# Overlapping a dense projection stage with both neighbouring layers, splitting weights once, and a second probability buffer

### What is the reference?

```python
x = x + tanh(g_xattn[0]) * L0_xattn(layernorm(x), ctx, ctx, wq, wk, wv, wo, mask)   # 32 heads of 16, 8 groups
x = x + tanh(g_ffn[0]) * L0_ffn(layernorm(x), ...)                                   # dense + LoRA
# second layer: 16 heads of 96, 4 key/value groups; keys and values from context AND x
hidden = concatenate([ctx, layernorm(x)], axis=1)          # 1601 + 256 rows
q = layernorm(x) @ Wq.T;  k = hidden @ Wk.T;  v = hidden @ Wv.T
attn = softmax(q @ k.T / sqrt(96)); out = (attn @ v) @ Wo.T
x = x + tanh(g_xattn[1]) * out
x = x + tanh(g_ffn[1]) * L1_ffn(layernorm(x), ...)          # routed to one of 8 experts
```

### What was edited?

Products of the dense stage become steps (`KP`) of the two layers' orders: eight of them in the tail of layer one, the other 92 at the head of layer two, where the first group's projections (TX, K, Q, V), its maxima pieces S and the splits of Wq and Wo stand between them. They use four PSUM banks (2, 3, 4, 6) and not eight. Layer two's first weights and the first three context chunks are loaded during the last batch of layer one, and the first two chunks are split by GpSimd there (the SBUF layout is reordered so that they overlay what is dead by then). Wq and Wo are split by GpSimd once for each of 4 groups of weights, stored to HBM (WQD, WOD) and later loaded already split; before, each of 16 groups loaded and split its own. PT1 has two buffers. Loads for the next group's keys, values and projections move to the beginning of a group.

```diff
     def tail():                                   # layer one
         o.other(("copyout", B * G0 - 1))
+        o.dense(1)
         o.item(("DEN", B * G0 - 1))
+        o.dense(2)
         o.item(("Y", b, 0))
         o.item(("Y", b, 1))
...
+        o.other(("root", b, 1))
+        o.dense(2)
+        o.other(("xn", b, 1))
+        o.dense(1)
+        o.item(("TX", b, 1, 0))
+        o.item(("TX", b, 1, 1))
+        o.dense(1)
+        o.item(("AX", b))
+        o.dense(1)
...
     def start_up():                               # layer two
+        n = first + 2
+        for g in reversed(range(G1)):
+            put(n, ("wq_in", g), ("wo_in", g), ("wqh", g), ("wql", g), ("woh", g), ("wol", g))
+            put(n + 6, ("wq_out", g), ("wo_out", g))
+            n += 9
+        put(dense // B + 4, ("k", 0), ("var", 0, 0), ("root", 0, 0))
+        put(dense // B + 5, ("xn", 0, 0))
+        put(dense // B + 7, ("TX", 0, 0, 0))
+        put(dense // B + 8, ("TX", 0, 0, 1))
+        for step in (("K", 0), ("Q", 0, 0), ("Q", 0, 1), ("V", 0, 0), ("V", 0, 1)):
+            put(n, step)
+            n += 1
+        put(n, ("wq", 1))
+        while o.dense_done < dense:
+            for step in at.get(o.dense_done, []):
...
+            o.dense(1)
+            o.piece()
+        for step in (("ones",), ("v", 0)):
             o.other(step)
...
         if G + 1 < NG:                            # beside(G)
-            put(0, ("kv", G + 1))
...
-            put(n, ("K", G + 1))
-            put(n + 1, ("Q", G + 1, 0))
-            put(n + 3, ("Q", G + 1, 1))
+            put(0, ("k", G + 1), ("v", G + 1), ("K", G + 1), ("Q", G + 1, 0))
+            put(1, ("Q", G + 1, 1))
...
+        KBANK = (2, 3, 4, 6)
...
+                elif kind == "wq_in":             # SyncE
+                    g = step[1]
+                    if g < G1 - 1:
+                        sp.wait_ge(wq_stored, 32 * (G1 - 1 - g))
+                    sp.dma_start(WqF[:], ...).then_inc(wq_in, 16)
...
+                elif kind == "wo_out":
+                    g = step[1]
+                    sp.wait_ge(pool1_done, pools1["wol", g] + 1)
+                    for hl, w in enumerate((WoH, WoL)):
+                        sp.dma_start(WOD[g, hl], ...).then_inc(wo_stored, 16)
...
-                    if m >= 1:                    # ScalarE, exp
-                        ae.wait_ge(p1_lo, m)
-                    ae.activation(PT1[0:w, h * BANK:(h + 1) * BANK], PS[0:w, st_bank(2 * m + h), :],
+                    if m >= 2:
+                        ae.wait_ge(p1_lo, m - 1)
+                    ae.activation(PT1[0:w, m % 2, h * BANK:(h + 1) * BANK], PS[0:w, st_bank(2 * m + h), :],
```

More of the change, by code:

```diff
@@ L95, in part, with dense @@
             self.plan.append(step)
+    def dense(self, n):
+        for _ in range(n):
+            self.other(("KP", self.dense_done))
+            self.dense_done += 1
     def item(self, step):
@@ L210, in beside @@
                 put(n + 2 + 5 * i, ("V", b + 1, i))
-            put(n + 19, ("ctx", b + 2))
+            if b + 2 < B:
+                put(n + 19, ("ctx", b + 2))
             for g in range(G0):
                 put(max(n + 20, (g + 1) * NT), ("vx", b + 1, g))
+        else:
+            put(6, ("first_in",))
+            for i in range(8):
+                put(16 + 3 * i, ("first_split", i))
         return at
@@ L327, in piece, with second_layer @@
         return True
-def second_layer(B, G1, NT, NS, QT, KC):
+def second_layer(B, G1, NT, NS, QT, first, dense):
     o = Order1(B, G1, NT, NS)
+    o.dense_done = first
     NG = B * G1
@@ L354, in start_up, with put @@
     def start_up():
[L355 to L359, removed]
-            o.other(step)
[L361 to L370, removed]
+        at = {}
+        def put(n, *steps):
+            at.setdefault(n, []).extend(steps)
+        n = first + 2
[13 more added lines that the diff above has]
+            for step in at.get(o.dense_done, []):
+                if step[0] in RING:
+                    o.item(step)
+                else:
+                    o.other(step)
+            o.dense(1)
+            o.piece()
+        for step in (("ones",), ("v", 0)):
+            o.other(step)
         while o.closed == 0:
@@ L382, in beside @@
         if G + 1 < NG:
-            put(0, ("kv", G + 1))
[L384 to L387, removed]
-            put(n, ("K", G + 1))
-            put(n + 1, ("Q", G + 1, 0))
-            put(n + 3, ("Q", G + 1, 1))
+            put(0, ("k", G + 1), ("v", G + 1), ("K", G + 1), ("Q", G + 1, 0))
+            put(1, ("Q", G + 1, 1))
             if G + 2 < NG:
[L392 to L395, removed]
+                put(2, ("wq", G + 2))
         if G >= 1:
@@ L402, in beside @@
             put(4 + ROWS, ("wo", G))
[L403 to L409, removed]
         if g == 0 and b >= 1:
@@ L556, in flamingo_kernel @@
         C = sb("C", [P, KC, N0], F32, mA)
+        mU = ExitStack()
+        LAN = sb("LAN", [P, 4, D], F32, mU)
+        LB = sb("LB", [P, 4, D], F32, mU)
+        GE = sb("GE", [P, 4, TILES, RANK], F32, mU)
+        mU.close()
+        KS = sb("KS", [P, 3, N0 + N0 % 2], BF16, mA)
+        QS = sb("QS", [P, 3, HQ], BF16, mA)
+        VS = sb("VS", [P, len(KT0), P], F32, mA)
+        RS = sb("RS", [P, 2, BANK], F32, mA)
+        Wq = sb("Wq", [P, KC, D], F32, mA)
+        Wk = sb("Wk", [P, KC, P], F32, mA)
+        Wv = sb("Wv", [P, KC, P], F32, mA)
+        QX = sb("QX", [R0 + 2, G0, HQ], BF16, mA)
+        KX = sb("KX", [R0 + 2, G0, N0], BF16, mA)
         XN = sb("XN", [P, QT, D], F32, mA)
@@ L612, in flamingo_kernel @@
         mK = ExitStack()
+        CF, CL = both("CF", "CL", [P, 3, KC, 450], mK)
         CH = sb("CH", [P, 3, KC, 450], F32R, mK)
-        CF, CL = both("CF", "CL", [P, 3, KC, 450], mK)
         KO = sb("KO", [P, 6, 2, 450], F32R, mK)
         mK.close()
+        V1H = sb("V1H", [P, 2, len(KT0), D1 + 1], F32R, mB)
+        V1L = sb("V1L", [P, 2, len(KT0), D1], F32R, mB)
+        PT1 = sb("PT1", [P, 2, HQ], F32, mB)
+        PH1 = sb("PH1", [P, 2, HQ], F32R, mB)
+        PL1 = sb("PL1", [P, 2, HQ], F32R, mB)
+        OS1 = sb("OS1", [D1 + 1, HQ], F32, mB)
+        OSH = sb("OSH", [D1, HQ], F32R, mB)
+        OSL = sb("OSL", [D1, HQ], F32R, mB)
+        XNF = sb("XNF", [P, KC, Q], F32, mB)
+        WR = sb("WR", [P, KC, P + E1], F32, mB)
+        WB = sb("WB", [P, D], F32, mB)
+        WH = sb("WH", [P, QT, P], F32, mB)
+        WHT = sb("WHT", [P, Q], F32, mB)
         WqH = sb("WqH", [P, KC, J * D1], F32R, mB)
@@ L788, in flamingo_kernel, with kv_bank, bank1, used1 @@
         NPR = [sum(p[1] <= n for p in products) for n in range(len(chunks))]
+        opens = [i == 0 or products[i - 1][1] != products[i][1] for i in range(len(products))]
+        EARLY = 2
+        KBANK = (2, 3, 4, 6)
+        def kv_bank(i):
+            return KBANK[i % len(KBANK)]
+        order1 = second_layer(B, G1, T1, NS, QT, order.dense_done, len(products))
+        plan1, made1 = order1.plan, order1.made
+        lns1 = {step[1:]: n for n, step in enumerate(s for s in plan1 if s[0] == "var")}
+        his1 = {step: n for n, step in enumerate(s for s in plan1 if s[0] in ("V", "K", "Q")
+                                                 or s[0] == "TX" and s[2] == 0)}
+        pools1 = {step: n for n, step in enumerate(s for s in plan1 if s[0] in ("PH", "wqh", "wql", "woh", "wol",
+                                                                               "osh", "osl", "ones"))}
+        CW2 = CH1[0][1]
+        def bank1(step):
+            return FREE_BANKS1[order1.bank[step]]
+        def used1(step):
+            return order1.turn[step] + 1
         def st_bank(i):
@@ L840, in _, with load_chunk, dense_product, products_stored @@
             sp.dma_start(gcol[:], gate_rep).then_inc(loaded_gcol, 16)
+            def load_chunk(n):
+                b, c = chunks[n]
+                s, w = CHK[c]
+                if n >= 3:
+                    sp.wait_ge(kv_ready, NPR[n - 3])
+                sp.dma_start(CF[:, n % 3, :, 0:w], ctxT[b, :, s:s + w].rearrange("(c p) n -> p c n", p=P)
+                             ).then_inc(loaded_c[n % 3], 16)
+            def dense_product(i):
+                kind, n, b, c, at = products[i]
+                if opens[i] and 3 <= n + 2 < len(chunks):
+                    load_chunk(n + 2)
+                s, w = CHK[c]
+                sp.wait_ge(kv_lo, i + 1)
+                if kind == "K":
+                    skip = w - 449 if c == len(CHK) - 1 else 0
+                    sp.dma_start(KD[b, :, at * P:(at + 1) * P, s + skip:s + w].rearrange("h p n -> p h n"),
+                                 KO[:, i % 6, :, skip:w].bitcast(F32)).then_inc(kv_stored[i % 6], 16)
+                else:
+                    rows = min(P, w - at)
+                    sp.dma_start(VD[b, :, s + at:s + at + rows, :].rearrange("h p n -> p h n"),
```

(140 more changed lines are left out.)

301 lines of the change are left out of this document (136 added, 165 removed).

### What did one profiled run look like?

How to read it: one execution, slowest core, us unless ns; L and a number is a source line. 1 busy time by engine, 2 the same in 40 slices (tenths; PEclk the granted TensorE clock), 3 DMA queues, 4 the chain that set the end, 5 groups by cost and what they waited for, 6 DMA issues and landing times. The chain is left out here.

```text
span 2691.3 us, 37493 instructions
## 1 busy us (share of the span) xinstructions
PE 2502.6 (93%) x13544; PEld 1568.0 (58%) x13544; DVE 1605.1 (60%) x3621; ACT 914.7 (34%) x1284; POOL 640.8 (24%) x630
## 2 busy tenths in 40 slices
PE   7899999999999999889978998999999999999997
PEld 4334433453344333279975676777767666776765
DVE  5656776667665766133334666676655666556664
ACT  1444444444444445423322222222222322223221
POOL 3000000000000000000013555444545554453543
PEclk8899999999999999989988898999989999999998
DMA  5130300021001100056661122211222221222200
GB/s 159 39 100 5 93 15 1 4 60 49 1 1 39 24 1 2 0 188 246 241 211 47 51 61 49 61 41 51 49 61 56 53 69 30 54 49 61 57 12 20
DMA packets 136347, 162.36 MB, mean 60 GB/s; under 512 B 67799, under 2 KB 114399, under 8 KB 136163
## 3 DMA queue, kind: packets, MB, share of 16 engines
q1 hardware_dynamic: 134578, 150.14, 20.3%
q0 software_dynamic: 1584, 9.84, 1.1%
HBM read 102.10 MB, written 41.44 MB: 53 GB/s over the span
## 5 line engine op out<-in xcount | busy, mean ns | idle before, releaser
L1593 DVE CUSTOM_DVE_ANT_0 junk<-PS,mq 128x400 bf16<-128x400 f32 (+1 forms) x1024 | 557.7, 573 | 224.1 <-PE PS L1153 215.4
L1464 ACT ACTIVATE PT<-PS 128x1024 f32<-128x1024 f32 (+1 forms) x416 | 424.8, 1023 | 503.6 <-PE PS L1220 503.3
L1518 ACT ACTIVATE PT<-PS 128x512 f32<-128x512 f32 (+1 forms) x480 | 263.9, 595 | 796.9 <-DVE PL L1730 714.5
L1730 DVE TENSOR_TENSOR PL<-PT,PH 128x1024 fp32r<-128x1024 f32 (+1 forms) x240 | 318.1, 1326 | 259.3 <-POOL PH L1064 258.7
L1064 POOL CAST PH<-PT 128x1024 fp32r<-128x1024 f32 (+1 forms) x240 | 250.3, 1043 | 629.3 <-ACT PT L1518 556.8
L1153 PE MATMUL PS<-KX,QX 96*128 96x400 bf16 (+1 forms) x1024 | 329.3, 342 | 11.7 <-DVE RC L1617 6.4
L1219 PE MATMUL PS<-QX,KX 98*128 98x512 bf16 (+1 forms) x832 | 321.9, 387 | 7.2 <-DMA QX<-NMT 7.2
L1220 PE MATMUL PS<-mT,identb 128*128 128x512 bf16 (+1 forms) x832 | 320.6, 385 | 0.0
L1708 DVE TENSOR_REDUCE pm<-PS 128x1 f32<-128x466 f32 x512 | 300.6, 635 | 23.9 <-PE PS L1322 22.1
L1235 PE MATMUL PS<-PT,VX 128*32 128x256 f32 (+1 forms) x3328 | 269.5, 396 | 15.1 <-ACT OS L1471 8.1
L1322 PE MATMUL PS<-K1H,Q1H 96*128 96x466 f32 x512 | 209.3, 434 | 17.6 <-DVE pm L1708 8.2
(11 more groups left out here) (196 smaller groups left out, 3814.8 us busy)
## 6 DMA issues: line engine op xcount, KB each, us to landing
VD<-KO SPq DMA_DIRECT2D x48, 384.0 KB, 2.4
KD<-KO SPq DMA_DIRECT2D x36, 384.0 KB, 2.9
WqF<-in_wq SPq DMA_DIRECT2D x16, 768.0 KB, 4.7
WoF<-in_wo SPq DMA_DIRECT2D x16, 768.0 KB, 5.6
KX<-KS SPq DMA_DIRECT2D x192, 50.0 KB, 2.2
C<-in_ctxT POOLq DMA_DIRECT2D x3, 3202.0 KB, 14.3
K1H<-KD SPq DMA_DIRECT2D x16, 600.4 KB, 5.1
K1L<-KD SPq DMA_DIRECT2D x16, 600.4 KB, 7.0
```

The costliest lines, as they stand in the source:

```text
L1464: ae.activation(PT[0:w, m % 2, :], PS[0:w, 2 + 2 * (m % 2):4 + 2 * (m % 2), :].rearrange("p a n -> p (a n)"), ACT.Exp, scale=D0 ** -0.5).t ...
L1518: ae.activation(PT1[0:w, h * BANK:(h + 1) * BANK], PS[0:w, st_bank(2 * m + h), :], ACT.Exp, scale=D1 ** -0.5).then_inc(exp1_done, 1)
L1593: ve.tensor_tensor_reduce(junk[:, bank_of[step], 0:w], PS[:, bank(step), 0:w], mq[:, row % QT, s:s + w], 1.0, MASKED, ALU.add, ALU.max, pm ...
L1730: ve.tensor_tensor(PL1[0:w, m % 2, :], PT1[0:w, :], PH1[0:w, m % 2, :].bitcast(F32), ALU.subtract).then_inc(p1_lo, 1)
```

### How long did it take before?

| what | value |
|---|---|
| time, median of 3 runs | 2697.45 us (2694.77 to 2697.83) |
| profiled execution: time, span | 2693.11 us, 2691.3 us |
| busy: PE, DVE, ACT, POOL | 2502.6, 1605.1, 914.7, 640.8 us |
| 1200 to 1350 us (dense stage): PE busy, granted clock, DMA share | 50 of each 50 us, 1.00, 0.68 to 0.71 |
| 1372 to 1440 us (end of dense, start of layer two): PE busy | 13.07 of 24, 19.54 of 24, 15.29 of 20 us |
| the same stretches: granted clock | 0.83, 0.81, 0.55 |
| 1700 to 2600 us (layer two): PE busy, granted clock, DMA share | 838.25 of 900 us, 0.93, 0.21 |
| POOL busy 1500 to 2640 us: PH1; weight splits (WqH, WqL, WoH, WoL) | 232.7; 57.8, 60.6, 46.8, 71.2 us |
| ACT waiting for DVE's PL before writing PT1, 1500 to 2640 us | 670.5 us, 199 times |

### Did it help?

Change in run time: -6.4%.

The changed kernel takes 2523.22 us (median of 4 runs, 2521.66 to 2526.07); the kernel before took 2696.2 us beside it. The ratio is 0.9359, with a 95% interval of 0.9343 to 0.9376: 173 us off, where 84 were forecast. The profiled execution has a span of 2520.4 us.

A forecast was written before the change was run, and what follows sets the result against it. TensorE was taken to bound the kernel, so only its idle time and slow clock could be won. The terms summed as 20 + 26 + 48 - 10 = 84 us off, so 2613 us, range 2565 to 2660.

The forecast's parts named there:

- the term for layer two's groups: Layer two's groups: half of 67 us of TensorE waits won, plus 15 us for the clock, 48 us off.
- Half of the waits: Layer two's groups: half of 67 us won, from waits of 30.0 (PH), 21.4 (maximum) and 15.6 us (S).
- 15 us for the clock: Layer two's groups: 15 us more off for TensorE's granted clock of 0.93.
- 20 at the end of layer one: End of layer one: eight products fill TensorE's waits, 18 us of idle time and some 2 of slow matmuls off.
- 32 less 6 at the start of layer two: Start of layer two: 32 us off for 12.6 us idle, maxima between products and slow clock; 6 given back.
- a loss of 6 us: Start of layer two: 6 us given back, as group 0's values load only after the last product is stored.
- The DMA charge of 10 us: 10 us lost: 19 MB of weight traffic joins a stage at DMA share 0.70; SyncE waits for GpSimd's splits before stores.
- the way to end slower: SyncE's split waits stall TensorE 20 us in each of four weight rounds, PH gains nothing: about 2715 us; chance of slower 0.06.

### Why was the prediction right on the direction and wrong on the size?

The main cause of the 173 us: in layer two's groups TensorE stopped waiting, and with the waits went most of its slow clock. In 15 groups, 1144.1 us before and 1006.8 after, idle time fell from 79.9 to 12.9 us and the busy time of the same matmuls by 70.3 us, the granted clock rising from 0.93 to 0.98. Three parts of the change act there: the second buffer for the exponentials, the earlier projections, and GpSimd without weight splits. With all three undone in the changed kernel (the splits as idle work), the groups took 1133.6 us and the kernel 2662.37.

The step that failed was the term for layer two's groups: "I count half of the 67 us, and 15 more for the clock: 48". It measured 137.3 us in 15 groups. The causes it named were the right ones; it was mis-sized twice.

- Half of the waits: all of them went. The prediction read three waits of TensorE, 67 us together (for PH, the high part of the exponentials, at a group's first tiles; for nm, the row maximum; at S, the matmuls for the maxima), and counted half of them without giving a reason, though each had a remedy of its own in the diff. With the earlier projections undone alone, the wait for nm came back at 20.8 us and that at S at 15.4 (2588.07 us); with GpSimd given the splits again as idle work, the wait for PH went from 3.6 to 34.6 us (2603.62 us); with the exponentials of a tile waiting again for the low part of the tile before, as with one buffer, the kernel took 2563.58 us. The largest single part is GpSimd's splits: 80 us when undone, and 62 when taken out alone in the kernel before.
- 15 us for the clock: up to 60 by the granted clock, and 70.3 in busy time. The clock of 0.93 over 1144 us meant up to 80 us of lost full-speed work, and most of that went with the same waits: in seven other kernels with 25.5, 41.1, 47.1, 48.8, 70.3, 72.7 and 79.9 us of idle time instead of 12.9, the busy time of these matmuls was 24 to 70 us longer, 0.8 to 1.9 us for each microsecond more of idle time.

The other terms came out right in sum, and that is luck: 36 us were forecast (20 at the end of layer one, 32 less 6 at the start of layer two, less 10 for crowded DMA queues), 37.4 measured, from two errors that cancel.

- Up to the first scores of layer two, 42 us were forecast (20 + 32 - 10) and 20.5 measured. At 1380 matmuls in both kernels, TensorE's idle time there fell only from 39.8 to 29.9 us, as 25.7 us of new waits came (the 12.8 and 12.9 us below).
- Within group 0, a loss of 6 us was forecast and a gain of 16.9 measured. The loss, a wait for the values of group 0, was not seen: in the 60.6 us from the first scores to that group's copy-out TensorE is busy 60.58 us, and the loads were issued during the wait for the maxima's DMA before.
- The eight products in layer one's tail filled its waits as forecast: from 1126 to 1170 us TensorE is busy 42.35 of 44 us at a clock of 1.00.
- The DMA charge of 10 us was too small. With a DMA share of 0.96 to 0.99 and stores that ScalarE waited for, TensorE lost 12.8 us of idle time, and up to 8.5 us more by the granted clock of 0.89 and 0.94. SyncE did wait in order for GpSimd's Wo splits, 21.2 us in four waits, and issued stores only after them; how the 12.8 us divide between this order and the crowded queues is not shown. The stall of TensorE of 20 us per weight round, the way to end slower, did not come. (Its 2715 us is not the sum of the terms given with it: 2697 - 46 + 80 is 2731.)
- Not foreseen: 12.9 us before the first scores. The maxima of group 0 were ready 41 us earlier, but M, the step that transposes them, stood behind the last product in TensorE's order, and SyncE issued its DMA after seven loads.

What stays open: 10.5 us of the groups' gain are with none of the three parts (the moved loads of keys and values are a candidate, not tried by themselves); the earlier projections were not tried alone in the kernel before; and the overlap of the dense stage was not undone by itself, so its part is read from the two traces alone. Why the parts overlap (40, 65 and 80 us one by one, 139 together) is argued, not shown: a late PH, a late PL (the low part) and a late maximum meet at the same group boundary.

### What carries over to other kernels?

A wait of TensorE that recurs every few tens of microseconds costs more than its idle time: here, about as much again in busy time, most of it slow matmuls. When a change removes such waits, take the idle time of the stretch and add the clock's loss, (1 - granted clock) times its length, for the share of the waits that goes. Worked out here after the fact, 67 of 80 us of idle time went, and 67/80 of 80 + 80 us is 134; 137.3 were measured. Work on an engine that is half idle still costs when it stands in the order ahead of the one result that TensorE needs next: ask what each small operation stands in front of, not how busy the engine is.

### What did the runs show of the hardware that had not been expected?

The clock fell without long waits. At one group boundary of the kernel before, with waits of 1.48 and 1.67 us, TensorE was granted 0.52 to 0.88 for 20 us, and the first fall came not after a wait but as one had only just begun, after five S matmuls that had taken 2.68 us behind VectorE's reductions. In the groups of the changed kernel the clock fell nine times with no wait before, each time right after 16 matmuls that stream one element each (0.64 and 0.50 from 2112 to 2116 us, TensorE busy 2.00 of each 2 us). So a TensorE that the profile shows as busy can still lose its clock.
